# Identity on GpSimd, factor presets as VectorE's first stage, and a new order of the stages ahead of the repeating list

**Profiler page.** One profiled execution on the slowest core, in us unless ns is written; L12 is line 12 of the kernel. 1 busy time (PEld: TensorE's weight loads), 2 busy tenths in 40 slices (PEclk: granted clock), 3 DMA queues, 4 the chain that ended last, 5 costly groups with the idle time before them and its releaser, 6 DMA issues.

```text
span 574.5 us, 15808 instructions; the slowest of 8 cores (567.9 to 574.5 us)
## 1 busy us (share of the span) xinstructions
PE 538.6 (94%) x5719; PEld 479.5 (83%) x5719; DVE 502.9 (88%) x1027; ACT 439.0 (76%) x1227; POOL 376.8 (66%) x448
## 2 busy tenths in 40 slices
PE   7697899999999999999999999999999999998996
PEld 5576788988898888889888979888888889887795
DVE  1897998998899999799999889999989898986675
ACT  3487789877879986968987787898787797866463
POOL 1128697687767769485867667685848482637574
PEclk9888899999999999999999999999999999999999
DMA  6115131411030222021113202020100000000001
GB/s 177 47 49 196 38 111 51 136 53 60 1 94 20 93 94 93 20 69 45 56 38 96 89 21 93 20 94 20 56 20 3 19 2 2 21 1 20 2 2 38
DMA packets 11324, 31.03 MB, mean 54 GB/s; under 512 B 1392, under 2 KB 4464, under 8 KB 11248
## 3 DMA queue, kind: packets, MB, share of 16 engines
q1 hardware_dynamic: 11104, 29.96, 16.0%
q10 hardware_dynamic: 144, 0.07, 0.0%
HBM read 29.43 MB, written 0.59 MB: 52 GB/s over the span
## 4 chain that ended last, share of the span: by engine, by line
PE 77%; ACT 9%; DVE 7%; issue 4%; DMA 2%; SPq 0%; POOLq 0%; POOL 0%; DVEq 0%; ACTq 0%
PE ps L679 14%; PE ps L860 7%; PE ps L701 7%; PE ps L834 5%; PE ps L808 5%; PE ps L718 5%; PE ps L739 4%; PE ps L750 4%; PE ps L821 4%; PE ps L793 4%; PE ps L761 3%; PE ps L767 3%; PE ps L799 3%; PE ps L891 2%; PE ps L777 2%
## 5 line engine op out<-in xcount | busy, mean ns | idle before, releaser
L1174 DVE SCALAR_TENSOR_TENSOR conv<-ps,par,conv 128x510 f32<-128x510 f32 (+2 forms) x192 | 140.6, 740 | 2.6 <-ACT conv L960 2.1
L679 PE MATMUL ps<-xb,wb 128*128 128x512 f32 x360 | 98.1, 407 | 0.1
L1222 DVE CAST_PREDICATED pl<-maskpar,ps 128x512 f16<-128x512 uint16 x96 | 67.4, 702 | 12.1 <-PE ps L750 11.1
L1014 ACT ACTIVATE t<-ps 128x512 f16<-128x512 f32 x96 | 57.9, 603 | 23.5 <-PE ps L761 22.0
L679 PEld LDWEIGHTS ps<-xb,wb 128*128 128x128 f32 x360 | 63.2, 189 | 11.2 <-issue 0.6
L1453 POOL TENSOR_TENSOR xo<-xo,zs 128x512 f32<-128x512 f32 (+1 forms) x34 | 41.9, 1233 | 34.5 <-DVE xo L1276 32.6
L1388 POOL TENSOR_TENSOR wb<-wraw,wb 128x512 fp32r<-128x512 f32 x45 | 57.1, 1280 | 8.3 <-DVE wb L1162 8.3
L1018 ACT ACTIVATE u<-ps 128x512 f16<-128x512 f32 x96 | 57.6, 600 | 3.5 <-PE ps L767 2.0
L960 ACT ACTIVATE conv<-ps,par 128x512 f32<-128x512 f32 x64 | 44.2, 692 | 20.3 <-PE ps L679 15.5
L860 PE MATMUL ps<-wo,xt 128*128 128x256 f32 x384 | 53.5, 287 | 0.0
L1393 POOL TENSOR_TENSOR wo<-wo_raw,wo 128x512 fp32r<-128x512 f32 x16 | 20.4, 1277 | 48.5 <-DVE wo L1167 48.5
(11 more groups left out here) (166 smaller groups left out, 1560.9 us busy)
## 6 DMA issues: line engine op xcount, KB each, us to landing
wraw<-in_Wqkvz SPq DMA_DIRECT2D x15, 768.0 KB, 4.5
decays<-rows_scratch SPq DMA_DIRECT2D x15, 512.0 KB, 3.8
wo_raw<-in_W_out SPq DMA_DIRECT2D x16, 256.0 KB, 3.3
ff_raw<-in_WdownT SPq DMA_DIRECT2D x1, 1024.0 KB, 8.5
ff_raw<-in_WupT SPq DMA_DIRECT2D x1, 1024.0 KB, 4.9
ff_raw<-in_WgateT SPq DMA_DIRECT2D x1, 1024.0 KB, 4.8
wraw<-in_Wqkvz SPq DMA_DIRECT2D x3, 256.0 KB, 9.5
xo<-in_xT SPq DMA_DIRECT2D x1, 512.0 KB, 5.6
```

The costliest lines, as they stand in the source:

```text
L679: last = nc.tensor.matmul(proj_bank[c][:, :], wb[a % 2][:, pw, k, c * D:(c + 1) * D], xb[:, px, k * S:(k + 1) * S], start=(i == 0), stop=( ...
L1014: nc.scalar.activation(halves(t16_, l, 0), packed(t_bank, l), ACT.Copy).then_inc(t_ready.sem, 1)
L1174: nc.vector.scalar_tensor_tensor(out=conv[c][:, back:S], in0=proj_bank[c][:, 0:S - back], scalar=tap(c, back, a), in1=conv[c][:, back:S], ...
L1222: nc.vector.copy_predicated(halves(pl[l], l, 0), mask[:, None, :, :].broadcast_to([128, NU, C // (4 << l), 2 << l]), packed(p_bank, l)).th ...
```

**Timings so far.**

- time, median of 3 runs: 574.66 us (572.99 to 576.14)
- profiled execution: 576.32 us, its span 574.5 us (slowest core)
- spans of the cores: 567.9 to 574.5 us
- TensorE busy (matmul): 538.6 us, 94% of the span
- VectorE busy: 502.9 us, 88%
- ScalarE busy: 439.0 us, 76%
- GpSimd busy: 376.8 us, 66%
- chain that ended last: TensorE 77%, ScalarE 9%, VectorE 7%, issue 4%, DMA 2%

**Task.**

```python
# x: (8, 512, 256); 16 key heads, 32 value heads of 128
qkvz = x @ W_qkvz ; ba = x @ W_ba
mixed = silu(conv4(concat(q, k, v)))              # causal, 4 taps, per channel
beta = sigmoid(b) ; g = -exp(A_log) * softplus(a + dt_bias)
# per head, per chunk (64 tokens in the reference, 128 in the kernel)
M = -tril((k * beta) @ k.T * decay, -1)
T = solve_triangular(eye - M, eye)                # the triangular inverse
v_new = T @ (v * beta) ; k_cumdecay = T @ (k * beta * exp(g))
# scan over chunks: vn = v_i - k_cumdecay @ state
#                   out = (q * exp(g)) @ state + attn @ vn ; state = state * exp(g_last) + ...
y = rmsnorm(core * silu(z)) * norm_weight @ W_out
x = layernorm(x + y)
x = layernorm(x + ternary_ffn(x))                 # silu(x Wup) * (x Wgate), Wdown
```

**Patch.** An identity in float16 is now made by GpSimd with a memset and an affine_select, ahead of all of its other work; before, VectorE cast it from the float32 identity that comes by DMA. The stage `presets` takes its scaled copy from it, no longer waits for the load, and stands first in START. All other stages of START are the same ones in another order; the whole of ORDER and TAIL is unchanged. The first part of both lists and the rest of the diff:

```diff
-    ("x_split",), ("warm", 0), ("g_ba",), ("g_soft", 0), ("load_raw", 0, 0), ("project", 0, K), ("conv", 0, K, 1),
-    ("project", 0, Q), ("mask_row", 0, 0), ("g_exp", 0), ("mask_row", 0, 1), ("g_exp", 1), ("rnorm", 0, K), ("split_low", 1, 0),
-    ("tap", 0, K), ("g_sums", 0), ("conv", 0, K, 2), ("conv", 0, K, 3), ("tap", 0, Q), ("conv", 0, Q, 1), ("split_low", 1, 1),
-    ("silu", 0, K), ("tap", 0, V0), ("conv", 0, Q, 2), ("tap", 0, V1), ("conv", 0, Q, 3), ("squares", 0, K), ("load_rows", 1, 0),
-    ("g_first", 0), ("diagonal", 0, 0), ("g_first", 1), ("load_rows", 0, 0), ("key_tokens", 0, 0), ("silu", 0, Q),
-    ("conv", 0, V0, 1), ("warm", 1), ("conv", 0, V0, 2), ("squares", 0, Q), ("diagonal", 0, 1), ("load_raw", 1, 0),
-    ("conv", 0, V0, 3), ("project", 0, V0), ("turn", 0, K), ("conv", 0, V1, 1), ("decay", 0, 0), ("g_soft", 1),
-    ("project", 0, V1), ("load_wout", 0, 0), ("split_high", 1, 0), ("keys", 0, 0), ("turn", 0, Q), ("spread", 0, 0),
-    ("project_z", 0, 0), ("conv", 0, V1, 2), ("column", 1, 0), ("kw", 0, 0), ("conv", 0, V1, 3), ("column", 1, 1),
-    ("split_low", 0, 0), ("g_sums", 1), ("split_high", 1, 1), ("split_low", 0, 2), ("warm", 2), ("z", 0, 0), ("system", 0, 0),
-    ("g_rows",), ("split_high", 0, 2), ("g_factors",), ("system", 0, 1), ("rounded", 0, 0), ("gram", 0, 0), ("gram", 0, 1),
-    ("rounded", 0, 1), ("rnorm", 0, Q), ("project", 1, K), ("attn", 0, 0), ("presets",), ("z", 0, 1), ("u_first", 0, 0),
-    ("tap", 1, K), ("u_first", 0, 1), ("silu", 0, V0), ("t_first", 0, 0), ("mask_row", 1, 0), ("silu", 0, V1), ("t_first", 0, 1),
-    ("project_z", 0, 1), ("warm", 3), ("attn", 0, 1), ("project", 1, Q), ("p_mm", 0, 0), ("t_copy", 0, 0), ("p", 0, 0),
-    ("u_copy", 0, 0), ("t_mm", 0, 0), ("conv", 1, K, 1), ("tap", 1, Q), ("conv", 1, K, 2), ("vt", 0, 0), ("mask_row", 1, 1),
-    ("t_copy", 0, 1), ("p", 0, 1), ("silu", 1, K), ("turn", 0, V0), ("conv", 1, K, 3), ("column", 2, 0), ("u_mm", 0, 0),
-    ("p", 0, 2), ("p_mm", 0, 1), ("split_high", 1, 2), ("low", 0, 0), ("u_copy", 0, 1), ("vt", 0, 1), ("t_mm", 0, 1),
...
+    ("presets",), ("load_wout", 0, 0), ("split_low", 0, 0), ("warm", 0), ("x_split",), ("g_ba",), ("g_soft", 0),
+    ("conv", 0, K, 1), ("project", 0, K), ("g_exp", 0), ("load_rows", 1, 0), ("tap", 0, K), ("project", 0, Q), ("tap", 0, Q),
+    ("g_sums", 0), ("conv", 0, K, 2), ("conv", 0, K, 3), ("mask_row", 0, 0), ("g_exp", 1), ("mask_row", 0, 1), ("conv", 0, Q, 1),
+    ("silu", 0, K), ("g_first", 0), ("rnorm", 0, K), ("conv", 0, Q, 2), ("conv", 0, Q, 3), ("warm", 1), ("g_first", 1),
+    ("tap", 0, V0), ("project", 0, V0), ("tap", 0, V1), ("split_low", 1, 0), ("project", 0, V1), ("conv", 0, V0, 1),
+    ("conv", 0, V0, 2), ("turn", 0, K), ("turn", 0, Q), ("split_low", 1, 1), ("spread", 0, 0), ("squares", 0, K),
+    ("conv", 0, V0, 3), ("key_tokens", 0, 0), ("split_high", 0, 1), ("silu", 0, Q), ("conv", 0, V1, 1), ("project_z", 0, 0),
+    ("g_soft", 1), ("diagonal", 0, 0), ("squares", 0, Q), ("diagonal", 0, 1), ("rnorm", 0, Q), ("split_high", 1, 0),
+    ("conv", 0, V1, 2), ("column", 1, 0), ("column", 1, 1), ("keys", 0, 0), ("conv", 0, V1, 3), ("g_sums", 1), ("decay", 0, 0),
+    ("split_high", 1, 1), ("kw", 0, 0), ("system", 0, 0), ("warm", 2), ("z", 0, 0), ("attn", 0, 0), ("mask_row", 1, 0),
+    ("g_rows",), ("gram", 0, 0), ("gram", 0, 1), ("system", 0, 1), ("u_first", 0, 0), ("project", 1, K), ("g_factors",),
+    ("t_first", 0, 0), ("mask_row", 1, 1), ("project_z", 0, 1), ("rounded", 0, 0), ("rounded", 0, 1), ("u_first", 0, 1),
+    ("z", 0, 1), ("split_high", 1, 2), ("t_first", 0, 1), ("tap", 1, K), ("warm", 3), ("silu", 0, V0), ("silu", 0, V1),
+    ("t_copy", 0, 0), ("u_copy", 0, 0), ("p_mm", 0, 0), ("attn", 0, 1), ("p", 0, 0), ("conv", 1, K, 1), ("project", 1, Q),
+    ("tap", 1, Q), ("conv", 1, K, 2), ("column", 2, 0), ("t_mm", 0, 0), ("vt", 0, 0), ("u_mm", 0, 0), ("p", 0, 1),
+    ("p_mm", 0, 1), ("turn", 0, V0), ("conv", 1, K, 3), ("p", 0, 2), ("load_rows", 2, 0), ("load_raw", 2, 0), ("t_copy", 0, 1),
+    ("conv", 1, Q, 1), ("p", 0, 3), ("silu", 1, K), ("load_raw", 1, 0), ("u_copy", 0, 1), ("vt", 0, 1), ("t_copy", 0, 2),
+    ("conv", 1, Q, 2), ("u_copy", 0, 2), ("t_mm", 0, 1), ("u_mm", 0, 1), ("squares", 1, K), ("conv", 1, Q, 3), ("p_mm", 0, 2),
+    ("split_high", 2, 0), ("t_copy", 0, 3), ("u_copy", 0, 3), ("tap", 1, V0), ("low", 0, 0), ("key_tokens", 1, 0),
...
@@ -498,7 +499,7 @@
 
         wba_in, x_in, alog_in, par_in, masks_in, y_in = (
             signal(n, 16) for n in ("wba_in", "x_in", "alog_in", "par_in", "masks_in", "y_in"))
-        made, preset, xs_high, xs_low = (signal(n) for n in ("made", "preset", "xs_high", "xs_low"))
+        made, ident_made, preset, xs_high, xs_low = (signal(n) for n in ("made", "ident_made", "preset", "xs_high", "xs_low"))
         ba_mm, ba_ready, abs_ready, exp_a, exp_abs, relu_ready = (
             signal(f"g_{n}") for n in ("ba_mm", "ba", "abs", "exp_a", "exp_abs", "relu"))
         g_chain, graw_ready, cum_mm, cum_ready, late_ready, by_head_ready, turn_rows_mm, rows_ready = (
@@ -1143,10 +1144,8 @@
                                         rowv[:, 0, 4 * g:4 * g + 4, None].broadcast_to([128, 4, C]), ALU.add).then_inc(column_added.sem, 1)
 
             def presets():
-                ve.wait_ge(par_in.sem, 16)
-                nc.vector.tensor_copy(ident16[:, :], ident).then_inc(made.sem, 1)
-                nc.vector.tensor_scalar(ident_esc[:, :], ident, ESC, None, ALU.mult).then_inc(made.sem, 1)
-                ve.wait_ge(made.sem, 4)
+                ve.wait_ge(ident_made.sem, 2)
+                nc.vector.tensor_scalar(ident_esc[:, :], ident16[:, :], ESC, None, ALU.mult).then_inc(made.sem, 1)
                 for l in range(LEVELS):
                     nc.vector.tensor_copy(pl[l][:, :, :], ident16[:, None, :].broadcast_to([128, NU, C])).then_inc(preset.sem, 1)
 
@@ -1372,6 +1371,11 @@
 
         @block.gpsimd
         def _(pool):
+            nc.gpsimd.memset(ident16[:, :], 0.0).then_inc(ident_made.sem, 1)
+            pool.wait_ge(ident_made.sem, 1)
+            nc.gpsimd.affine_select(out=ident16[:, :], in_=ident16[:, :], compare_op=ALU.not_equal, fill=1.0, base=0,
+                                    pattern=[[-1, C]], channel_multiplier=1).then_inc(ident_made.sem, 1)
+
             def split_sequence():
 
                 pool.wait_ge(xs_high.sem, 1)

```

More of the change, by code:

```diff
@@ L150 @@
-    ("project_z", 0, 1), ("warm", 3), ("attn", 0, 1), ("project", 1, Q), ("p_mm", 0, 0), ("t_copy", 0, 0), ("p", 0, 0),
-    ("u_copy", 0, 0), ("t_mm", 0, 0), ("conv", 1, K, 1), ("tap", 1, Q), ("conv", 1, K, 2), ("vt", 0, 0), ("mask_row", 1, 1),
-    ("t_copy", 0, 1), ("p", 0, 1), ("silu", 1, K), ("turn", 0, V0), ("conv", 1, K, 3), ("column", 2, 0), ("u_mm", 0, 0),
-    ("p", 0, 2), ("p_mm", 0, 1), ("split_high", 1, 2), ("low", 0, 0), ("u_copy", 0, 1), ("vt", 0, 1), ("t_mm", 0, 1),
-    ("conv", 1, Q, 1), ("t_copy", 0, 2), ("u_mm", 0, 1), ("conv", 1, Q, 2), ("split_low", 1, 2), ("p_mm", 0, 2), ("turn", 0, V1),
@@ new lines @@
+    ("conv", 1, Q, 1), ("p", 0, 3), ("silu", 1, K), ("load_raw", 1, 0), ("u_copy", 0, 1), ("vt", 0, 1), ("t_copy", 0, 2),
+    ("conv", 1, Q, 2), ("u_copy", 0, 2), ("t_mm", 0, 1), ("u_mm", 0, 1), ("squares", 1, K), ("conv", 1, Q, 3), ("p_mm", 0, 2),
+    ("split_high", 2, 0), ("t_copy", 0, 3), ("u_copy", 0, 3), ("tap", 1, V0), ("low", 0, 0), ("key_tokens", 1, 0),
+    ("rnorm", 1, K), ("turn", 0, V1), ("p", 0, 4), ("column", 2, 1), ("tap", 1, V1), ("t_copy", 0, 4), ("split_low", 1, 2),
+    ("t_mm", 0, 2), ("u_copy", 0, 4), ("silu", 1, Q), ("t_copy", 0, 5), ("u_mm", 0, 2), ("column", 0, 1), ("turn", 1, K),
@@ new lines @@
+    ("p_mm", 0, 3), ("project", 1, V0), ("u_copy", 0, 5), ("conv", 1, V0, 1), ("t_mm", 0, 3), ("decay", 1, 0), ("squares", 1, Q),
+    ("low", 0, 1), ("u_mm", 0, 3), ("p_mm", 0, 4), ("project", 1, V1), ("silu", 1, V0), ("conv", 1, V0, 2), ("conv", 1, V1, 1),
+    ("p", 0, 5), ("mask_row", 2, 0), ("rounded", 1, 0), ("rounded", 1, 1), ("t_mm", 0, 4), ("z", 1, 0), ("mask_row", 2, 1),
+    ("column", 3, 0), ("u_mm", 0, 4), ("conv", 1, V0, 3), ("spread", 1, 0), ("split_low", 2, 0), ("mask_row", 3, 0),
@@ new lines @@
+    ("p_mm", 0, 5), ("t_mm", 0, 5), ("keys", 1, 0), ("u_mm", 0, 5), ("y_copy", 0, 0), ("z", 1, 1), ("diagonal", 1, 0),
+    ("load_rows", 3, 0), ("turn", 1, Q), ("split_low", 0, 1), ("column", 3, 1), ("conv", 1, V1, 2), ("conv", 1, V1, 3),
+    ("resid_mm", 0, 0), ("silu", 1, V1), ("tap", 2, K), ("resid", 0, 0), ("residual", 0, 0), ("resid_mm", 0, 1), ("resid", 0, 1),
+    ("system", 1, 0), ("gram", 1, 0), ("gram", 1, 1), ("attn", 1, 0), ("fix", 0, 0), ("tap", 2, Q), ("t_copy", 1, 0),
+    ("u_copy", 1, 0), ("system", 1, 1), ("fix", 0, 1), ("split_high", 2, 1), ("fix_mm", 0, 0), ("fix_mm", 0, 1), ("vt", 1, 0),
@@ new lines @@
+    ("u_first", 1, 0), ("y_copy", 0, 1), ("q_part", 0, 1), ("project_z", 1, 0), ("project_z", 1, 1), ("y", 0, 0),
```

(25 more changed lines are left out.)

**Forecast.** TensorE, 99% busy from about 60 us, was taken as the bound, so only the start, where VectorE carries the path, could gain. Taking 2.6 us off VectorE's path gave 574.66 - 2.6 = 572.1 us, range 568.8 to 575.6.

**After the run.** The kernel needs nearly the same time, 0.31% less.

The changed kernel took 573.08 us (median of 22 runs) against 574.63 us before (22 runs). The ratio of the changed kernel to the one before is 0.9969, with a 95% interval from 0.9959 to 0.998: 1.8 us less (574.63 x 0.0031), with an interval from 1.1 to 2.4 us. The profiled execution had core spans of 566.3 to 571.5 us, where before it was 567.9 to 574.5 us.

The account below looks back on a forecast made before the run.

Parts of the forecast that it names:

- The chain of waits runs through the presets, 2.6 us: Start, VectorE before head 0's first inverse step: identity, scaled copy and six copies lie on the chain, about 2.6 us.
- TensorE can start the product 1.7 us earlier: TensorE's first product of head 0: with one head 1 projection (about 1.7 us) behind it, starts at about 42.2 us.
- The projection takes some of that back: Head 1's moved projection then stands ahead of TensorE's next product and takes back some of 1.7 us; no size given.
- Most likely 2.6 us: Whole kernel: the most likely gain, equal to the time taken off VectorE's path to the mask product and its transpose.
- The two steps that I named: TensorE's start of head 0: first product 1.7 us earlier, then the projection behind it takes some back.
- my 1.7 to 3 us: Whole kernel: the range counted for the time gained.
- The other moves hold the same work in nearly the same order: Rest of the reordered start list: both gate chains of VectorE remain; no gain or loss counted.
- The way to the slower side that I named: Head 0's six inverse levels: half a microsecond more wait each, 3 us, giving 577.7 us; slower by over 0.5%: 0.14.

**Why the prediction was right, and which terms were off.**

I predicted 572.1 us, 2.6 us less than before, with a range of 568.8 to 575.6 us and equal chances for faster by over 0.5% and for within 0.5%. The measured ratio is 0.9969 (0.9959 to 0.998), 1.8 us less at a median of 573.08 us: forecast in its direction, inside the range, and within 0.5%.

Milestones below are counted from the start of VectorE's first decay product, each in one profiled execution, mean of the eight cores unless said. A factor copy is VectorE's masked copy into `pl`, one for each of the six levels of a head's inverse; a head begins with its first.

**Main cause.** The gain needs two edits of the change at once. The presets (2.6 us of VectorE) leave the path between the decay products and the first transpose of head 0, and TensorE no longer executes a projection of head 1 ahead of the product that reads this transpose. With the presets alone moved the ratio was 0.9999 (0.9987 to 1.001). With the projection alone moved it was 0.9991 (0.9972 to 1.001). With both, and nothing else of the new order, it was 0.9959 (0.9944 to 0.9975). The changed kernel with the projection put back in front had 0.9996 (0.9984 to 1.0008).

**"The chain of waits runs through the presets, 2.6 us", and the product waited for the transpose: true of the chain, but worth nothing by itself.** The two engines were almost level before the change. The transpose ended at 43.85 us, and TensorE's product of head 0 started at 43.91 us with no idle time in front of it, straight behind the projection (the chain's piece, then TensorE's timeline, core 1 before):

```profile
43.18 0.67 DVE t L1214
```

```profile
42.35 1.63 PE L679 MATMUL ps<-xb,wb 128*128 128x512 f32 x6
```

The chain shows the engine that ended last, not how close the next one is. With the presets alone gone, the first factor copy came 0.07 us sooner (7.07 against 7.14 us), and VectorE waited 1.81 us for TensorE.

**"TensorE can start the product 1.7 us earlier": right.** The product started at 5.01 us in the changed kernel instead of 6.63 (slowest cores), and the first factor copy of head 0 at 5.53 us instead of 7.14, 1.6 us sooner.

**"The projection takes some of that back": right.** At the second factor copy 1.12 us of the 1.61 us were left.

**"Most likely 2.6 us": the term of the sum that was too large.** TensorE's queue bounded the first step to 1.7 us, and I took the presets' full length as if the rest would come later. Head 4 began 2.08 us sooner, and the ratio gives 1.8 us. The two steps that I named lead only to the 1.12 us at the second copy; that the total still lies in my 1.7 to 3 us is in part luck, as the next paragraph shows.

**What the sum did not have: a cast beside GpSimd's additions.** Before, VectorE's cast of weights between the fifth and the sixth factor copy of head 0 ran beside GpSimd's additions into the decays and took 1.03 to 1.30 us on all eight cores; on the slowest it stands on the chain that ended last. The sixth copy came 3.85 us behind the fifth. In the changed kernel the cast is not there and this step takes 3.13 us, so the gain grows by 0.72 us to 2.16 us at the sixth copy. With only the two edits the cast took 0.42 us on four cores, where they brought VectorE to it ahead of the additions, and the step took 3.46 us in the mean. With the presets alone moved, one core of eight happened to have the cast at 0.42 us, and it began head 4 at 125.45 us, ahead of the others (126.19 to 128.59 us) and of every core before (126.25 us at least).

**"The other moves hold the same work in nearly the same order": right for the total, not for what lies between.** The two edits alone brought head 4 1.91 us forward and the whole change 2.08 us, so the rest of the new order is worth about 0.2 us there, and the ratios of the two (0.9969 and 0.9959) overlap. In between, head 1 came 2.87 us sooner with the whole change and 1.91 us with the two edits. The stretch from head 1 to head 4 then took 94.55 us (125.05 - 30.50) with every move and 93.76 us both before and with the two edits alone. So the new order gave 0.8 us back. The loss lies between head 1's fourth factor copy and head 2's fourth, which took 33.03 us after and 32.00 us before and with the two edits (ahead of it, from head 1's first copy to its fourth, the changed kernel was 0.2 us quicker); which move does so was not tried.

**The way to the slower side that I named did not occur.** It was a wait on each of head 0's six inverse levels. They were not stretched as a whole: from the first to the fifth factor copy the mean grew by 0.2 us (10.29 before, 10.46 after), and from the first to the sixth it shrank by 0.5 us (14.14 before, 13.59 after). But the new order is not harmless. With the presets back on VectorE ahead of the first mask product and made from the loaded identity, it was 2.0 us slower than before (ratio 1.0035, 1.0022 to 1.0049).

**What to carry to other kernels.**

When a chain of waits runs through work that can be moved away, look at when the engine that consumes its result would have come free otherwise: here TensorE had no idle time in front of the product, and removing 2.6 us of VectorE's work brought the next step 0.07 us forward until a second edit cleared TensorE's queue. Engines that walk one list in order hold each other through what merely stands in front, so move the producer's filler and the consumer's filler together, and test each alone and both. Before moving a stage of VectorE or adding one, see which GpSimd work the stages behind it will then run beside.

**What the runs showed of the hardware that I had not expected.**

Two of VectorE's instructions took about three times as long beside GpSimd's additions into the decays: a mask product 1.23 instead of 0.38 us, a cast 1.26 instead of 0.42 us. With the new order and the presets back on VectorE's path, the cores of one execution differed by such stretched rows alone ahead of the first factor copy. It came 7.53 us after the first decay product on the core whose additions began behind both, 8.38 to 9.23 us on the seven others, and 5.53 us in the changed kernel. So the presets' delay of 2.0 us grew by up to 1.7 us.

The granted clock during head 0's inverse varied between cores of one execution, and with it the milestones, although the first two factor copies agreed to 0.01 us before. The windows from 50 to 60 us of core 0 and of core 7 before (busy us of TensorE, its weight loads, VectorE, ScalarE and GpSimd, then the granted clock, the DMA share and GB/s):

```profile
50.00:60.00 10.00, 7.51 (x92) 6.12 (x93) 9.41 (x15) 7.57 (x18) 7.33 (x9) 1.00 0.32 120
```

```profile
50.00:60.00 10.00, 7.59 (x83) 6.60 (x84) 8.73 (x13) 7.56 (x18) 7.23 (x8) 0.83 0.35 128
```

Core 0 began head 4 126.25 us after its first decay product, core 7 127.59 us. TensorE was busy for about three quarters of this window on both, and 0.83 is a mix of the clock's two levels, 2.4 and 1.2 GHz. Four of the eight cores before (1, 4, 6 and 7) began head 4 1.0 us or more behind the first core, and each of them shows a clock of 0.83 to 0.87 in a window between 40 and 60 us; after, TensorE is busier there, and only core 6 did (126.13 against 124.87 to 124.93 us on the other seven), at 0.83. Core 0 after:

```profile
50.00:60.00 10.00, 8.37 (x100) 7.24 (x100) 9.66 (x17) 9.00 (x20) 8.23 (x12) 1.00 0.37 133
```

Between the least disturbed cores the gain at head 4 is 1.4 us (126.25 to 124.87); the other 0.7 us of the 2.08 us mean come from cores that no longer fall behind the first. Whether the busier TensorE causes that was not tested: each profile is one execution. With the two edits alone four cores again were 1.0 us or more behind the first, and they are the four (0, 2, 4 and 7) whose cast ahead of the sixth factor copy took 0.90 to 1.30 us; three of them show a clock of 0.83 in the window from 50 to 60 us, and core 4 shows 1.00.
